# One product with B in seven of the scan stage moved from VectorE to GpSimd, by way of ScalarE

**Profile.** The page is one execution under the profiler, slowest core; times in us unless marked ns, Lnnn a source line. Parts: engine busy times, 40 slices in busy tenths (PEclk is TensorE's granted clock), DMA queues, the critical chain, the costliest instruction groups (busy, mean ns, idle before and its releaser), DMA issues. The chain is left out here.

```text
span 1223.7 us, 9473 instructions
## 1 busy us (share of the span) xinstructions
PE 1078.3 (88%) x3294; PEld 369.1 (30%) x3294; DVE 964.5 (79%) x635; ACT 549.0 (45%) x574; POOL 878.0 (72%) x348
## 2 busy tenths in 40 slices
PE   7789999889988999989978878599999999996675
PEld 2233333333232333324322222223333333332221
DVE  1499999899998999999989999600296796969771
ACT  5755857796657464756573634111111020110321
POOL 0079799888878778978988966400098969789890
PEclk9879999899999989998988989879999999998787
DMA  2144355434354434453434444163849595682502
GB/s 78 71 141 151 140 157 137 156 123 153 121 157 123 153 122 138 136 173 126 170 121 138 133 144 136 25 153 76 129 102 188 84 204 83 141 133 39 107 1 73
DMA packets 106863, 150.95 MB, mean 123 GB/s; under 512 B 62818, under 2 KB 75848, under 8 KB 106816
## 3 DMA queue, kind: packets, MB, share of 16 engines
q1 hardware_dynamic: 104832, 143.65, 44.7%
q10 hardware_dynamic: 1984, 6.70, 2.0%
HBM read 123.27 MB, written 10.70 MB: 109 GB/s over the span
## 5 line engine op out<-in xcount | busy, mean ns | idle before, releaser
L690 POOL TENSOR_TENSOR hc<-h,c_rep 128x1024 f32<-128x1024 f32 x192 | 451.2, 2358 | 175.7 <-DVE h L734 169.5
L734 DVE TENSOR_TENSOR_SCAN h<-a,bu 128x1024 f32<-128x1024 f32 x192 | 439.0, 2286 | 20.1 <-ACT a L564 2.4
L390 PE MATMUL y_ps<-hc,ident 128*128 128x512 f32 x768 | 384.7, 625 | 2.9 <-POOL hc L690 1.7
L564 ACT ACTIVATE a<-dt,a_neg 128x1024 f32<-128x1024 f32 x192 | 218.6, 1148 | 224.5 <-DVE h L734 216.6
L724 DVE TENSOR_TENSOR bu<-bu,u 128x1024 f32<-128x1024 f32 x192 | 232.1, 1209 | 16.2 <-PE bu L369 16.2
L1147 POOL TENSOR_TENSOR prod_p<-vw,at 128x3584 f32<-128x3584 f32 x18 | 130.2, 7235 | 124.2 <-DMA vw<-v_d 120.8
L390 PEld LDWEIGHTS y_ps<-hc,ident 128*128 128x128 f32 x768 | 145.3, 197 | 213.3 <-issue 188.7
L1028 PE MATMUL sc_ps<-x,w_up 128*64 128x512 f32 x672 | 177.6, 604 | 0.0
L1028 PE MATMUL sc_ps<-x,w_low 96*64 96x512 f32 x672 | 177.3, 603 | 0.0
L369 PE MATMUL bu<-st,pick 96*64 96x512 bf16 (+1 forms) x512 | 120.2, 394 | 47.0 <-DVE h L734 41.3
L1098 ACT ACTIVATE sc<-sc_ps,rel 128x512 f32<-128x512 f32 x24 | 16.6, 690 | 248.4 <-PE sc_ps L1028 248.4
(11 more groups left out here) (124 smaller groups left out, 928.3 us busy)
## 6 DMA issues: line engine op xcount, KB each, us to landing
c_rep<-c_d SPq DMA_DIRECT2D x128, 512.0 KB, 3.6
c_rep<-c_d SPq DMA_DIRECT2D x128, 256.0 KB, 3.9
vw<-v_d SPq DMA_DIRECT2D x24, 532.0 KB, 9.6
x<-qk SPq DMA_DIRECT2D x66, 171.0 KB, 6.4
scores_d<-sc ACTq DMA_DIRECT2D x24, 196.0 KB
at<-scores_d SPq DMA_DIRECT2D x24, 196.0 KB, 4.7
x<-qk SPq DMA_DIRECT2D x22, 152.0 KB, 6.7
v_d<-v SPq DMA_DIRECT2D x4, 541.5 KB, 6.2
```

Source lines behind the costliest of these rows:

```text
L390: mm = pe.matmul(y_ps[:, cols(th)], ident[:, :], hc[:, k % HC_RING, cols(th)], start=(n == 0 and d == 0), stop=(n == N_ST - 1))
L564: nc.scalar.activation(a[:, k % A_RING, :], dt[:, tile % 2, :], ACT.Exp, scale=a_neg[:, kind_of(tile), n:n + 1]).then_inc(exp_done, 1)
L690: nc.gpsimd.tensor_tensor(hc[:, k % HC_RING, :], h[:, k % H_RING, :], c_rep[:, k % C_RING, :], ALU.mult).then_inc(hc_done, 1)
L734: nc.vector.tensor_tensor_scan(scan_order(h[:, k % H_RING, :], d), scan_order(a[:, k % A_RING, :], d), scan_order(bu[:, k % 2, :], d), 0.0 ...
```

**Starting point.**

- time, median of 3 runs: 1225.19 us (1224.32 to 1225.77)
- the profiled execution: 1225.61 us
- its span in the trace: 1223.7 us
- mean granted TensorE clock: 0.94
- first and last busy of the scan stage: about 55 and 750 us
- VectorE busy in the whole span: 964.5 us (79%)
- GpSimd busy in the whole span: 878.0 us (72%)
- ScalarE busy in the whole span: 549.0 us (45%)

**Task.**

```python
def step(h, inp):
    dt_t, B_t, C_t, x_t = inp
    h = jnp.exp(dt_t[:, :, None] * A) * h + (dt_t * x_t)[:, :, None] * B_t[:, None, :]
    y_t = jnp.einsum('ben,bn->be', h, C_t)
    return (h, y_t)
...
y = ys.transpose(1, 0, 2) + xr * D
y = y * jax.nn.silu(z)
return y @ W_out
```

**Modification.** In 27 of the 192 units (`POOL_UNITS`) the product of B and u is made by GpSimd, three units ahead of its scan. Transfers replicate the row of B over 128 partitions into one of two buffers, as they do with C; GpSimd multiplies it by u in place; ScalarE copies the product into the PSUM buffer from which VectorE scans. TensorE's spreading and VectorE's product are left out in these units. The stored tensor `c_d` becomes `bc_d` with the rows of B in it too, and the weights `pick` shrink from 128 copies of a column to one column that is read with stride 0. The waits that counted units of `spread` and `bu_done` count with `products_before`.

```diff
+POOL_UNITS = (4, 18, 22, 36, 38, 46, 51, 53, 65, 68, 80, 83, 97, 99, 113, 117, 126, 130, 136, 147, 153, 163, 165, 177,
+              181, 185, 189)
+B_RING, B_AHEAD, B_LOAD = 2, 3, 3
...
+def products_before(k):
+
+    return k - sum(1 for i in POOL_UNITS if i < k)
...
-        pick = sb("pick", [ROWS - RANK, N_ST, 128], BF16)
+        pick = sb("pick", [ROWS - RANK, N_ST], BF16)
...
+        b_rep = sb("b_rep", [128, B_RING, L])
...
+            def replicate(ring, slot, k, first_row, done):
+
+                kind, i, d = TILE_ORDER[k // N_ST]
+                row = first_row + k % N_ST
+                if kind == "L":
+                    sp.dma_start(ring[:, slot, :], bc_d[2 * i + d, row:row + 1, :].to_broadcast([128, L]))\
+                        .then_inc(done, 16)
+                else:
+                    for part in range(2):
+                        sp.dma_start(ring[E_HI * part:E_HI * part + E_HI, slot, :],
+                                     bc_d[2 * (2 * i + part) + d, row:row + 1, :].to_broadcast([E_HI, L]))\
+                            .then_inc(done, 16)
+
+            def load_b(k):
+                i = POOL_UNITS.index(k)
+                for b, d in tile_seqs(k // N_ST):
+                    sp.wait_ge(c_stored[seq_slot(b, d)], 16 * (b // 2 + 1))
+                if i >= B_RING:
+                    sp.wait_ge(b_copied, i - B_RING + 1)
+                replicate(b_rep, i % B_RING, k, 0, b_in[i % B_RING])
+
...
+                replicate(c_rep, k % C_RING, k, N_ST, c_in[k % C_RING])
+                if k + B_LOAD in POOL_UNITS:
+                    load_b(k + B_LOAD)
...
-                if k >= UNITS:
+                if k >= UNITS or k in POOL_UNITS:
                     return
...
-                        mm = pe.matmul(bu[rows, k % 2, cols(th)], pick[:, n, 0:rows.stop - rows.start],
+                        mm = pe.matmul(bu[rows, k % 2, cols(th)],
+                                       pick[:, n:n + 1].to_broadcast([ROWS - RANK, rows.stop - rows.start]),
                                        st[:, seq_slot(b, d), cols(th)], start=True, stop=True)
...
-                    act.dma_start(c_d[2 * b + d], dbc[N_ST:2 * N_ST, slot, :]).then_inc(c_stored[slot], 16)
+                    act.dma_start(bc_d[2 * b + d], dbc[0:2 * N_ST, slot, :]).then_inc(c_stored[slot], 16)
...
+            def copy_b(k):
+
+                if k not in POOL_UNITS:
+                    return
+                i = POOL_UNITS.index(k)
+                act.wait_ge(b_times_u, i + 1)
+                act.wait_ge(scanned, k - 1)
+                nc.scalar.activation(bu[:, k % 2, :], b_rep[:, i % B_RING, :], ACT.Copy).then_inc(b_copied, 1)
...
                 copy_y(k)
+                copy_b(k + 1)
                 decay(k + 2)
...
+            def b_product(k):
+
+                if k not in POOL_UNITS:
+                    return
+                i, tile = POOL_UNITS.index(k), k // N_ST
+                pool.wait_ge(soft, 4 * (tile + 1))
+                pool.wait_ge(b_in[i % B_RING], 16 * b_loads(i))
+                nc.gpsimd.tensor_tensor(b_rep[:, i % B_RING, :], b_rep[:, i % B_RING, :], u[:, tile % 2, :],
+                                        ALU.mult).then_inc(b_times_u, 1)
+
             for k in range(UNITS):
+                b_product(k + B_AHEAD)
                 read_out(k)
...
-                dve.wait_ge(bu_done, k + 1)
+                if k in POOL_UNITS:
+                    dve.wait_ge(b_copied, POOL_UNITS.index(k) + 1)
+                else:
+                    dve.wait_ge(bu_done, products_before(k + 1))
...
-            nc.vector.tensor_copy(pick[:, :, :], pick_f.unsqueeze(2).broadcast_to([ROWS - RANK, N_ST, 128]))\
-                .then_inc(set_up, 1)
+            nc.vector.tensor_copy(pick[:, :], pick_f).then_inc(set_up, 1)
...
             for k in range(UNITS):
-                times_b(k)
+                if k not in POOL_UNITS:
+                    times_b(k)
                 scan(k)
```

More of the change, by code:

```diff
@@ L115, in tile_of, with mamba @@
     return TILE_ORDER.index((kind, i, d))
-def mamba(nc, t, x1, bn_stats, c_d):
+def mamba(nc, t, x1, bn_stats, bc_d):
     with ExitStack() as ctx:
@@ L194, in mamba @@
         c_in = [sem(f"c_in{i}") for i in range(C_RING)]
+        b_in = [sem(f"b_in{i}") for i in range(B_RING)]
+        b_times_u = sem("b_times_u")
+        b_copied = sem("b_copied")
         block = ctx.enter_context(nc.Block())
@@ L246, in _, with b_loads @@
                     sp.wait_ge(hc_done, k - C_RING + 1)
[L247 to L255, removed]
+                replicate(c_rep, k % C_RING, k, N_ST, c_in[k % C_RING])
+                if k + B_LOAD in POOL_UNITS:
+                    load_b(k + B_LOAD)
         def c_loads(k):
             return sum(len(tile_seqs(i // N_ST)) for i in range(k % C_RING, k + 1, C_RING))
+        def b_loads(i):
+            return sum(len(tile_seqs(POOL_UNITS[j] // N_ST)) for j in range(i % B_RING, i + 1, B_RING))
         @block.tensor
@@ L483, in xp_left @@
                     left(act, J("xp", b, d, 1))
-                    act.dma_start(c_d[2 * b + d], dbc[N_ST:2 * N_ST, slot, :]).then_inc(c_stored[slot], 16)
+                    act.dma_start(bc_d[2 * b + d], dbc[0:2 * N_ST, slot, :]).then_inc(c_stored[slot], 16)
                     if b >= 2:
-                        act.wait_ge(spread, N_ST * (tile_of("H", 0, d) + 1))
+                        act.wait_ge(spread, products_before(N_ST * (tile_of("H", 0, d) + 1)))
                     nc.scalar.activation(st[:, slot, :], dbc[0:ROWS - RANK, slot, :], ACT.Copy).then_inc(st_high, 1)
@@ L515, in softplus @@
                 if tile >= 2:
-                    act.wait_ge(bu_done, N_ST * (tile - 1))
+                    act.wait_ge(bu_done, products_before(N_ST * (tile - 1)))
                 nc.scalar.activation(u[:, tile % 2, :], t3[:, :], ACT.Identity, bias=1.0).then_inc(soft_act, 1)
@@ L722, in times_b @@
                     dve.wait_ge(soft, 4 * (tile + 1))
-                dve.wait_ge(spread, k + 1)
+                dve.wait_ge(spread, products_before(k + 1))
                 nc.vector.tensor_tensor(bu[:, k % 2, :], bu[:, k % 2, :], u[:, tile % 2, :], ALU.mult)\
@@ L1306, in program @@
             nc.sbuf_tensor("bn_stats", [C, 2 * B, nc.vector.BN_STATS_DIM], F32) as bn_stats:
-        mamba(nc, t, x1, bn_stats, nc.dram_tensor("c_d", (2 * B, N_ST, L), F32, kind="Internal").ap())
+        mamba(nc, t, x1, bn_stats, nc.dram_tensor("bc_d", (2 * B, 2 * N_ST, L), F32, kind="Internal").ap())
         attention(nc, t, x1, bn_stats, scratch)
```

**After the run.** Run time went down by 1.2%.

The changed kernel takes 1212.07 us (1209.37 to 1215.17, four runs), against 1225.48 us for the kernel before beside it: a ratio of 0.988 [0.9866, 0.9899], 13.4 us less. The profiled execution took 1210.56 us, with a span of 1208.8 us. Beside the last three experiments, one run of the kernel before took 3479.12 us, in a slow state, and stands in no ratio.

What follows compares the result with a forecast made beforehand. The prediction took VectorE to bound the scan stage: 34 us off its path less 10 us for stalls gives 24 us less, 1201 us. The range was 1191 to 1213 us in 8 of 10 cases.

Steps and rivals of the forecast that it cites:

- VectorE bounds the stage, and 34 us come off its path: Scan stage: without VectorE's product, 27 units take about 2.25 us instead of 3.51; up to 34 us less.
- ScalarE's copies cost nothing, because each can run while VectorE is at the unit before: Scan stage: 27 copies of an estimated 1.15 us, 31 us against 217 us of ScalarE's waiting; no cost.
- GpSimd becomes as full as VectorE, and clusters of side jobs with a product near them hold VectorE up: Scan stage: GpSimd gets 64 us of products; side jobs near a product hold VectorE up, 10 us taken off.
- the 1 us of the sum: Scan stage: what is left of GpSimd's 99 us wait, with 64 us more work and a 34 us shorter stage.
- Ten us taken off for stalls: Scan stage: VectorE held up by GpSimd's lag, estimated as four or five stalls of one GpSimd pass; 10 us.
- A slower kernel, if GpSimd falls behind in most tiles: Scan stage: 27 products on the path, 2.36 us in place of 1.26; 30 us more, 1255 us; slower 0.09.

Runs made afterwards that it cites:

- the last three experiments: Changed kernel without ScalarE's copies, scan reading old PSUM: 1212.94 us; that with GpSimd multiplying 16 of 1024 columns: 1201.98 us; changed kernel with 20 units: 1204.61 us.

**Why the prediction was nearly right.**

The forecast was 24 us less, 34 us off VectorE's path and 10 us lost to stalls; 13.4 us less were measured. The 1212.07 us lie inside the range of 1191 to 1213 us, but at its very edge: the direction and the bound were right, the gain was little more than half of the forecast.

The main cause of the outcome: the change took 32.6 us of products off VectorE, which sets the length of the scan stage (232.1 to 199.5 us of busy time), and lost 18.9 us of that again in new waits of VectorE (36.3 to 55.2 us), nearly all because of seven of the 27 units, in which GpSimd or ScalarE came late. With these seven given back to VectorE, the kernel took 1204.61 us against 1226.99, or 22.4 us less, close to 20 x 1.21 = 24 us, and the new waits were down from 18.9 to 2.9 us; with all 27 it gains 13.4 us. The added transfers of B do not show as a cause: GpSimd waited only 1.1 us for them.

**VectorE bounds the stage, and 34 us come off its path.** Right: 32.6 us went.

**ScalarE's copies cost nothing, because each can run while VectorE is at the unit before.** Wrong in four units (38, 53, 136, 153): there the scan waited 9.8 us for the copy. The total load (27.6 us) was no trouble; the place was. The copy may start only when the scan two units earlier has freed the PSUM buffer, so it has one unit of time, and ScalarE takes its queue in order. In units 38 and 53 ScalarE's own side jobs stood ahead; in unit 53 a group of normalisation jobs with two table loads stood ahead, and the copy came 7 us after GpSimd had finished the product. The Trainium skill says that ScalarE's, VectorE's and GpSimd's queues are strictly first in, first out ("PSUM — Partial Sum Buffer", section "Engine vs sequencer instructions"). The trace agrees: product done at 242.04 us, copy at 249.11 us, behind the jobs. In units 136 and 153 ScalarE did not work but waited, 4.48 and 3.37 us, for a subtraction of GpSimd that stood ahead of the copy; so GpSimd's lag reaches the scan through ScalarE's queue as well.

**GpSimd becomes as full as VectorE, and clusters of side jobs with a product near them hold VectorE up.** Right as a mechanism: in the scan stage GpSimd is now busy for 655.45 of 698.3 us and VectorE for 641.00; GpSimd's wait for the scan fell from 99.3 to 34.1 us (not to the 1 us of the sum, in part because the stage became 14.3 us shorter and not 34); and the scan waited 6.7 us for GpSimd to read the states of three units earlier, first of all at units 46 and 65, where a side job stands by the product. But being full is not what costs: with 20 units GpSimd waited only 39.4 us and held the scan up nowhere.

**Ten us taken off for stalls.** This is the term that was mis-sized: 18.9 us were lost. It was priced for GpSimd alone, as four or five passes. It lacked ScalarE's late copies, and that the two lags hide one another. With GpSimd multiplying 16 of 1024 columns the kernel took 1211.14 us; with the copies left out (and the scan reading old data in PSUM) 1212.94 us; with both, 1201.98 us. Against the kernel before beside each, that is 15.6, 14.1 and 25.0 us less, where the changed kernel gains 13.4. Remove one lag, and VectorE comes earlier to the next wait, for the other lag or for jobs behind it: with the copies gone, the scan's waits for GpSimd rose from 6.7 to 10.6 us and the products' waits for TensorE from 17.6 to 24.5 us.

**A slower kernel, if GpSimd falls behind in most tiles.** It did not: VectorE stopped for GpSimd's reading of the states in three of the 27 units (46, 65 and 147).

What stays open is the last 8 us: with both lags removed the kernel gained 25.0 us, not the 32.6 us of the products. VectorE then still waited 22.0 us for TensorE's spreading, against 14.9 in the kernel before, and some 3 us more for decays. That these jobs simply did not get shorter when VectorE did is read from the waits; it was not tried.

**What to carry to other kernels.**

When work moves off the bounding engine, look beyond the receivers' total load at each place where the result is handed over: how long before its use may each hop start, and what stands ahead of it in that queue there. Units whose hand-over falls among side jobs are better left where they were: 20 moved units brought 22 us, 27 brought 13. And do not acquit a cause because removing it alone changes nothing; two lags that cover for each other showed here only when both were gone.

**What the runs showed of the hardware.**

A scan on VectorE with both inputs in SBUF did not run beside GpSimd's products, which read SBUF too. Without the copy into PSUM the 27 scans took 4.67 us on average in place of 2.29, and the kernel 1275.10 us. One that started with GpSimd idle took 2.27 us, and GpSimd's next product 4.25 in place of 2.35 us; one that started while GpSimd had instructions lined up took 8.45 us, ending 2.2 us after the last of them. So ScalarE's copy, 1.02 us each, is what makes the move to GpSimd pay. The Trainium skill has a rule for this: "A DVE instruction with two SBUF inputs contends with a GpSimd instruction that reads SBUF" ("SBUF — State Buffer", section "Who interferes with whom"), and calls the shared ports an exclusive lock. The trace agrees, and adds how long the loser waited: of the 15 scans that were slowed, 12 ended 2.15 us after the last of a run of GpSimd's instructions, and three got in between two of them. What decides between the two is not shown.
